# Normalising an attention output: two TensorE transposes replaced by 32 by 32 block transposes on VectorE

### What is the reference?

```python
def _mha(q, k, v, wq, wk, wv, wo):
    ...
    scores = jnp.einsum('bqhd,bkhd->bhqk', qh, kh) / jnp.sqrt(dh)
    attn = jax.nn.softmax(scores, axis=-1)
    ctx = jnp.einsum('bhqk,bkhd->bqhd', attn, vh).reshape(B, S, d)
    return ctx @ wo
for c in range(6):
    ...
    q = ew[c, 0] * (nodes[in_q] @ We[eq] + be[eq])
    ...
    o = _mha(q, k, v, Wq[c], Wk[c], Wv[c], Wo[c])
    nodes[c] = act_w[c] * o + q
return _layernorm(nodes[5], ln_g, ln_b)
```

### What was edited?

The raw output is transposed from PSUM by VectorE in 32 by 32 blocks, which puts features and sum of each head side by side in one row for each token, into space that the causal mask held in the first layer. VectorE takes the reciprocals of the sums, multiplies, and transposes the 128 by 256 result back in blocks. The order of features that comes out is another one, so the rows of the output weights are loaded in that order. The six TensorE transposes of a step, the copy of the raw output and ScalarE's copy of the second transpose are gone. The copy of the row maxima (`copy_rows`) moves from VectorE to ScalarE, the projection is issued ahead of `project_v` and its result is copied in the same slot, VectorE's third pair of maxima is taken apart around the second transpose, and on GpSimd the last layernorm's offset is added in another slot and the store comes after `split`.

```diff
-            def copy_raw(d):
-                dve.wait_ge(B["pv_ok"], d.n + 1)
...
-                dve.tensor_copy(raw, bank[OUT][:, :]).then_inc(B["raw_ok"].sem, 1)
...
+            def normalise(d):
+                blocks = outT.rearrange("p (g b w) -> p g b w", g=2, w=VW)
                 dve.wait_ge(B["pv_ok"], d.n + 1)
+                dve.transpose(outT, bank[OUT][:, :]).then_inc(B["outT_ok"].sem, 1)
+                dve.wait_ge(B["outT_ok"].sem, B["outT_ok"].at(d.n))
+                dve.reciprocal(rec.rearrange("p (g b) -> p g b", g=2), blocks[:, :, :, DH]).then_inc(B["rec_ok"].sem, 1)
+                dve.wait_ge(B["rec_ok"].sem, B["rec_ok"].at(d.n))
+                dve.tensor_tensor(ctxc.rearrange("p (b g d) -> p b g d", g=2, d=DH), blocks[:, :, :, 0:DH],
+                                  rec.rearrange("p (g b) -> p g b", g=2).unsqueeze(3).to_broadcast([P, 2, T // VW, DH]), ALU.mult)\
+                    .then_inc(B["ctxc_ok"].sem, 1)
+            def transpose_back(d):
+                if d.n > 0:
+                    dve.wait_ge(B["node_ps"].sem, B["node_ps"].at(d.n - 1))
+                dve.wait_ge(B["ctxc_ok"].sem, B["ctxc_ok"].at(d.n))
+                dve.transpose(ctxT, ctxc).then_inc(B["ctxT_ok"].sem, 1)
...
 VectorE, phase:
                     maxes(s, 1)
-                if m is not None:
-                    copy_rows(m)
-                if d is not None:
-                    copy_raw(d)
                 if d is not None:
                     normalise(d)
+                if s is not None:
+                    maxes(s, 2, (0,))
+                if d is not None:
+                    transpose_back(d)
...
-                    maxes(s, 2)
+                    maxes(s, 2, (1,))
                     maxes(s, 3)
...
 ScalarE, phase:
-                if z is not None and not z.last:
-                    copy_node(z)
                 if x is not None:
                     exps(x, 0)
...
+                if m is not None:
+                    copy_rows(m)
...
-                if d is not None:
-                    copy_ctxT(d)
                 if x is not None:
                     exps(x, 3)
+                if d is not None and not d.last:
+                    copy_node(d)
...
 TensorE, phase:
-                if d is not None:
-                    transpose_raw(d)
                 if a is not None:
                     project_qk(a)
-                if d is not None:
-                    transpose_ctx(d)
                 burst((3,), (3,))
...
+                if d is not None:
+                    project(d)
                 if m is not None:
                     project_v(m, a)
-                if d is not None:
-                    project(d)
```

More of the change, by code:

```diff
@@ L145, in build @@
         head_mask = cst[0:QK, C_HEAD:C_HEAD + GH]
+        outT = cst[:, C_MASK:C_MASK + 2 * T]
         sign_col = cst[:, C_SIGN:C_SIGN + 1]
@@ L258, in build @@
         probT = [carve(KT * H, T) for _ in range(2)]
-        raw = carve(2 * T)
         rec = carve(KT * H)
-        ctxc = carve(KT, D)
+        ctxc = carve(T)
         ctxT = carve(T)
@@ L287, in chain @@
             return {e: Event(one, k + 1, len(events)) for k, e in enumerate(events)}
-        L = names("x_first x_half x_in const_in wa_in gk_in wo_in mlp_in cols_in nodew_in scal_in ln_in")
+        L = names("x_first x_half x_in const_in wa_in gk_in wo_in mlp_in cols_in nodew_in wout_in scal_in ln_in")
         S = names("wa_ok we_t we_c fold_ps fold_ok be_c "
@@ L300, in build @@
         B = names("qk_ps v_ps2 qk_ok hi_ok lo_ok vals_ok s_ps max_ok mhi_ok mrest_ok mmid_ok mlo_ok mt_ps mt_ok x_ps exp_ok pv_ok "
-                  "node_ok vones out_ok out_stored last_stored")
+                  "node_ok vones off_ok out_ok out_stored last_stored")
         A.update(chain("ln1", "bn1 mv1 ve_ok rl ra rb rc rstd1_ok"))
@@ L307, in build @@
         B.update(chain("fin", "frl fra frb frc frd fr_ok fnb_ok fyn_ok"))
-        B.update(chain("fout", "fg_ok fb_ok"))
+        B.update(chain("fout", "fg_ok"))
         A.update(chain("logsig", "zb_ok za_ok e_ok l_ok gl_ok"))
@@ L314, in build @@
         S.update(chain("bias", "bias_ps bias_c bo_ps bo_ok bias_f nb_b nb_ps"))
-        B.update(chain("ctx", "raw_ok rawT_ps rec_ok ctxc_ok ctxT_ps ctxT_ok node_ps"))
+        B.update(chain("ctx", "outT_ok rec_ok ctxc_ok ctxT_ok node_ps"))
         a_ps = [sem(f"a_ps{t}") for t in range(TPI)]
@@ L450, in final_scale @@
             eng.wait_ge(B["fg_ok"].sem, B["fg_ok"].at(f))
-            eng.tensor_tensor(fyn, fyn, lng[:, 1:2, :].to_broadcast([P, KT, D]), ALU.add).then_inc(B["fb_ok"].sem, 1)
-            eng.wait_ge(B["fb_ok"].sem, B["fb_ok"].at(f))
             eng.tensor_tensor(tiles, fyn, tiles, ALU.add).then_inc(B["out_ok"], 1)
@@ L478, in _ @@
             sp.dma_start(xall[:, TILES // 2:, :], x_d[:, TILES // 2:, :]).then_inc(L["x_in"], 16)
+            for h in range(H):
+                at = VW * (h % GCOL) + DH * (h // GCOL)
+                sp.dma_start(w_out[at:at + DH, :, :], a["L0_ffn_Wo"][:, DH * h:DH * h + DH, :].rearrange("c d n -> d c n")).then_inc(L["wout_in"], 16)
             def stack(a):
@@ L582, in split, with last_offset @@
                     .then_inc(B["lo_ok"], 1)
+            def last_offset(z):
+                tiles = xall[:, ds(z.f * KT, KT), :]
+                pool.wait_ge(A["xn2_ok"], ITERS)
+                pool.tensor_tensor(tiles, tiles, lng[:, 1:2, :].to_broadcast([P, KT, D]), ALU.add).then_inc(B["off_ok"], 1)
             def split_maxima(m):
@@ L610, in stack_heads @@
                 pool.wait_ge(L["scal_in"], 32)
+                pool.wait_ge(L["wout_in"], 16 * H)
                 for c in range(NODES):
                     pool.tensor_tensor(w_res[:, c, :], we_raw[:, GRAPH[c]["e"][0], :], scal[:, 3 * c:3 * c + 1].to_broadcast([P, D]), ALU.mult)
-                    n = pool.tensor_tensor(w_out[:, c, :], wo_raw[:, c, :], scal[:, 18 + c:19 + c].to_broadcast([P, D]), ALU.mult)
+                    n = pool.tensor_tensor(w_out[:, c, :], w_out[:, c, :], scal[:, 18 + c:19 + c].to_broadcast([P, D]), ALU.mult)
                 n.then_inc(S["scaled_ok"], 1)
@@ L635, in phase @@
                 if v is not None and v.last and v.n < STEPS - 1:
+                    pool.wait_ge(B["off_ok"], v.f + 1)
                     final_scale(pool, v)
+                if z is not None and z.c == 3:
+                    last_offset(z)
+                if a is not None:
+                    split(a)
+                if v is not None and v.last and v.n < STEPS - 1:
                     pool.wait_ge(B["out_ok"], v.f + 1)
                     pool.dma_start(out_d[v.f], xall[:, v.f * KT:v.f * KT + KT, :]).then_inc(B["out_stored"], 16)
-                if a is not None:
-                    split(a)
             pool.wait_ge(L["ln_in"], 32)
@@ L809, in copy_vals, with copy_rows @@
                 act.activation(v[:, :, :, 0:DH], bank[IN][:, 0:T].rearrange("p (k h d) -> p k h d", k=KT, h=H), ACT.Copy).then_inc(B["vals_ok"], 1)
-            def copy_ctxT(d):
-                act.wait_ge(B["ctxT_ps"].sem, B["ctxT_ps"].at(d.n))
-                act.activation(ctxT, bank[OUT][:, 0:T], ACT.Copy).then_inc(B["ctxT_ok"].sem, 1)
+            def copy_rows(m):
+                act.wait_ge(B["mt_ps"], m.n + 1)
+                old = at_slot(m.n, 2)
+                if old is not None:
+                    act.wait_ge(m_in[old.n % 2], 32 * old.uses(2))
+                act.activation(mrows[m.n % 2][:, :], bank[IN][0:MCOLS, 0:P].bitcast(BF16), ACT.Copy).then_inc(B["mt_ok"], 1)
             def final_rows(z):
@@ L1109, in last_bias, with maxes @@
                 dve.tensor_copy(nb5[:, :], bank[6][:, 256:256 + D]).then_inc(S["prep_d"], 1)
-            def maxes(s, k):
+            def maxes(s, k, halves=(0, 1)):
                 qt, g = unit(k)
-                for e in range(2):
+                for e in halves:
                     dve.wait_ge(B["s_ps"], s.n * UNITS + 2 * k + e + 1)
@@ L1122, in maxes @@
                                       negate=True).then_inc(B["max_ok"], 1)
-            def copy_raw(d):
+            def normalise(d):
+                blocks = outT.rearrange("p (g b w) -> p g b w", g=2, w=VW)
                 dve.wait_ge(B["pv_ok"], d.n + 1)
-                if d.n > 0:
-                    dve.wait_ge(B["rawT_ps"].sem, B["rawT_ps"].at(d.n - 1))
-                dve.tensor_copy(raw, bank[OUT][:, :]).then_inc(B["raw_ok"].sem, 1)
[L1131 to L1148, removed]
+                dve.transpose(outT, bank[OUT][:, :]).then_inc(B["outT_ok"].sem, 1)
+                dve.wait_ge(B["outT_ok"].sem, B["outT_ok"].at(d.n))
+                dve.reciprocal(rec.rearrange("p (g b) -> p g b", g=2), blocks[:, :, :, DH]).then_inc(B["rec_ok"].sem, 1)
+                dve.wait_ge(B["rec_ok"].sem, B["rec_ok"].at(d.n))
+                dve.tensor_tensor(ctxc.rearrange("p (b g d) -> p g b d", g=2, d=DH), blocks[:, :, :, 0:DH],
```

(12 more changed lines are left out.)

### What did one profiled run look like?

How to read it: one execution, slowest core, us unless ns; L and a number is a source line. 1 busy time by engine, 2 the same in 40 slices (tenths; PEclk the granted TensorE clock), 3 DMA queues, 4 the chain that set the end, 5 groups by cost and what they waited for, 6 DMA issues and landing times.

```text
span 1109.5 us, 28104 instructions
## 1 busy us (share of the span) xinstructions
PE 1052.3 (95%) x10281; PEld 741.3 (67%) x10281; DVE 816.8 (74%) x1792; ACT 727.1 (66%) x1605; POOL 448.0 (40%) x884
## 2 busy tenths in 40 slices
PE   8888999988999999999999999999999999999984
PEld 4765655545776677777777777677777777777762
DVE  5457777766788877777777788777777777777873
ACT  3346666652676767776776677767776776777674
POOL 3422232333333333343343378833433343333366
PEclk9889999998999999999999999999999999999997
DMA  9000000015765666666766766676667667666630
GB/s 233 3 1 1 1 0 0 1 27 69 103 92 89 94 96 100 91 97 98 98 88 103 98 98 107 111 98 98 89 100 99 95 90 100 102 90 99 98 50 29
DMA packets 83549, 87.02 MB, mean 78 GB/s; under 512 B 11482, under 2 KB 69342, under 8 KB 83422
## 3 DMA queue, kind: packets, MB, share of 16 engines
q1 hardware_dynamic: 81774, 83.17, 50.0%
q0 software_dynamic: 848, 2.11, 0.8%
q10 hardware_dynamic: 800, 0.05, 0.0%
HBM read 6.51 MB, written 2.10 MB: 8 GB/s over the span
## 4 chain that ended last, share of the span: by engine, by line
PE 76%; DVE 9%; POOL 4%; issue 4%; ACT 4%; DMA 1%; SPq 1%; DVEq 0%; ACTq 0%; POOLq 0%
PE bank L1212 67%; PE bank L1575 5%; PE bank L1582 3%; DVE region L1121 1%; DVE region L1053 1%; DMA mst<-mrows 1%; SPq L493 1%; PE bank L1548 1%; DVE region L937 1%; POOL hl L578 1%; DVE region L1048 1%; POOL hl L581 1%; ACT region L771 1%; DVE region L1041 1%; DVE region L1000 0%
## 5 line engine op out<-in xcount | busy, mean ns | idle before, releaser
L1121 DVE TENSOR_REDUCE region<-bank 128x2 f32<-128x512 f32 x768 | 483.6, 683 | 98.0 <-PE bank L1212 87.7
L795 ACT ACTIVATE region<-bank 128x512 f32<-128x512 f32 x768 | 407.0, 599 | 191.9 <-PE bank L1212 185.8
L1212 PE MATMUL bank<-st 48*128 48x256 f32 x3072 | 307.9, 325 | 4.2 <-DVE region L1121 4.2
L578 POOL TENSOR_TENSOR hl<-qk,one_col 128x512 fp32r<-128x512 f32 x96 | 100.0, 1042 | 435.9 <-ACT qk L760 435.7
L1212 PEld LDWEIGHTS bank<-st 48*128 48x128 f32 x3072 | 242.5, 189 | 17.8 <-DVE region L1121 4.6
L1212 PE MATMUL bank<-region 128*32 128x256 f32 (+3 forms) x3554 | 250.0, 378 | 1.8 <-DVE region L1155 0.6
L1212 PEld LDWEIGHTS bank<-region 128*32 128x32 f32 (+2 forms) x3554 | 131.5, 117 | 84.5 <-issue 16.3
L1212 PE MATMUL bank<-mst,ones 64*128 64x512 bf16 x768 | 150.0, 387 | 2.7 <-DMA mst<-mrows 2.7
L581 POOL TENSOR_TENSOR hl<-qk,hl 128x512 fp32r<-128x512 f32 x96 | 122.2, 1273 | 7.5
L1143 DVE RECIPROCAL region<-bank 128x16 f32<-128x16 f32 x96 | 24.7, 257 | 75.0 <-PE bank L1575 75.0
L1212 PEld LDWEIGHTS bank<-mst,ones 64*128 64x128 bf16 x768 | 36.9, 93 | 62.7 <-issue 38.5
(11 more groups left out here) (195 smaller groups left out, 1444.6 us busy)
## 6 DMA issues: line engine op xcount, KB each, us to landing
st<-hl SPq DMA_DIRECT2D x576, 128.0 KB, 4.6
mst<-mrows SPq DMA_DIRECT2D x192, 6.0 KB
out<-xall POOLq DMA_DIRECT2D x15, 128.0 KB, 2.3
xall<-in_L_attn_hidden_states SPq DMA_DIRECT2D x1, 768.0 KB, 8.5
cst<-in_constants SPq DMA_DIRECT2D x1, 514.5 KB, 4.0
xT<-in_L_ffn_Wq SPq DMA_DIRECT2D x1, 384.0 KB
xT<-in_L_ffn_Wk SPq DMA_DIRECT2D x1, 384.0 KB
xT<-in_L_ffn_Wv SPq DMA_DIRECT2D x1, 384.0 KB
```

Of the source, the lines that this page charges most:

```text
L578: pool.tensor_tensor(to[:, 0::2, :], qk[a.n % 2], one_col[:, :].unsqueeze(2).to_broadcast([P, 2, T]), ALU.mult)\
L795: act.activation(to, x_bank(x, k, e)[:, :].rearrange("p (j q) -> p j q", j=2), ACT.Exp).then_inc(B["exp_ok"], 1)
L1121: dve.tensor_reduce(mx[s.n % 2][:, to:to + 2], s_bank(s, k, e)[:, :].rearrange("p (j k) -> p j k", j=2), AX_X, ALU.max, negate=True).then_ ...
L1212: return pe.matmul(o, w, x, start=start, stop=stop, skip_group_check=skip)
```

### What were the times without the change?

| | |
|---|---|
| median of 3 runs | 1111.68 us |
| profiled execution: time, span | 1111.26 us, 1109.5 us |
| busy in the span: PE, DVE, ACT, POOL | 95%, 74%, 66%, 40% |
| chain that ended last, by engine | PE 76%, DVE 9%, POOL 4%, issue 4%, ACT 4% |
| node slots | 96; 59 of them in the 500 us from 400 to 900, so 8.47 us each |
| mean granted TensorE clock | 0.982 of full speed |

### Did it help?

The kernel now needs 3.3% less time.

The changed kernel takes 1076.04 us (median of four runs, 1070.53 to 1076.23) against 1111.51 us for the kernel before, one run more than in the table above: ratio 0.967, with a 95% interval from 0.964 to 0.971. The profiled execution is the fastest of the four, 1070.53 us with a span of 1068.3 us.

A forecast was written before the change was run, and what follows sets the result against it. TensorE bounds the node slots; removing 0.87 us from each gives a floor of about 1028 us. The query and key round trip allows 7.8 to 7.9 us slots, keeping some 58 us: 1054 us, range 1030 to 1088 us.

The forecast's parts named there:

- TensorE was the bound, and the six transposes are worth 0.87 us a slot: Node slots: TensorE busy 99.83 of 100 us; four raw-output transposes hold it 0.50 us, two of the context 0.37 us.
- That all of it stays until the next bound: Node slots: everything taken off TensorE's queue is on the path until something else takes over; 96 slots make 84 us.
- ScalarE loses work: Node slots: ScalarE, with 28 us in 100 to spare, gets less work from the change; no size given.
- VectorE fits in: Node slots: VectorE's 6.4 busy us a slot become about 6.6, which fits into 7.6 us, except in 16 slots.
- the copy's rate for the block transposes: VectorE: a 0.67 us copy becomes a same-size transpose; the 128 by 256 transpose is estimated at 0.4 us.
- the way to the slower side: VectorE's PSUM block transpose takes two to three times the copy's time; slot 8.6 us, 1125 us; chance of slower 0.09.
- 16 slots, those with the last layernorm's sums: Slots that also hold the last layernorm's sums: VectorE's work does not fit there, so they stay over 8 us.
- The round trip of query and key as the next floor: Projection, copy, split, six DMA issues (3.9 to 4.9 us), maxima's two, due two slots later: shortest slot about 7.8 us.

### Why was the prediction right, and where it was too hopeful?

**The main cause.** A slot is one step of the pipelined loop, and TensorE bounded it. Taking six transposes off TensorE brought the kernel from 1111.5 to 1076.0 us and the shortest slot from 8.45 to 7.80 us, but nearly 30 us of the gain are lost to one DMA round trip: SyncE copies query and key into a stack with six DMAs, and the row maxima, which TensorE needs at the start of a slot, come behind them with two more. With only four of the six stack DMAs the kernel takes 1046.6 us, TensorE is busy 100 us of 100, and the wait is gone. In the full kernel TensorE's matmuls wait 23.6 us for the maxima (2.7 us before), and the maxima's DMA and SyncE's issues are 27% of the chain that ended last (2% before).

**TensorE was the bound, and the six transposes are worth 0.87 us a slot: right.** Before, the four transposes of the raw output held TensorE from 619.80 to 620.30 and the two of the context from 621.34 to 621.71. After, the stretch from the start of the query and key projection to the burst of score matmuls behind it is what remains of the 1.91 us between 619.80 and 621.71: 1.06 us (610.07 to 611.13), 0.85 us less.

**That all of it stays until the next bound: missed by 0.19 us a slot.** The shortest slot fell by 0.65 us, from 8.45 to 7.80 us. TensorE now comes to a score bank in the burst behind that projection before ScalarE has read it: the burst's stretch grew from 0.79 us (621.71 to 622.50) to 0.98 us (603.34 to 604.32). With four stack DMAs and exponentials of half the width the shortest slot is 7.61 us and the time 16.9 us less than with four stack DMAs alone. In the kernel before, the burst's last matmuls and the group behind them read:

```profile
621.75 0.82 PE L1212 MATMUL bank<-st 48*128 48x256 f32 x8
622.50 0.71 PE L1212 MATMUL bank<-w_fold,region 128*128 128x128 f32 x4
```

The prediction had said "ScalarE loses work" and stopped there; ScalarE's place in TensorE's order counted, not its sum.

**VectorE fits in: right, but not for the long slots.** The prediction took the copy's rate for the block transposes, and they took 705 ns for 128 by 512 (the copy 669 ns) and 434 ns for 128 by 256 (0.4 us was the estimate). The Trainium skill, page "Vector Engine (DVE) Microarchitecture Reference", section "The reshape front-end and per-opcode configuration", says of the transpose mode that it is "Pipelined to sustain one element per cycle per lane", and the trace agrees in so far as the transpose takes 5% more than the copy of the same shape. So the way to the slower side, a transpose of two to three times the copy's time, did not happen. With every maximum taken over half of the keys VectorE was busy 54.8 us in 100 in place of 80.3, and the time was 1071.7 us, a ratio inside the changed kernel's interval. The prediction also said that VectorE would keep 16 slots, those with the last layernorm's sums, over 8 us. That failed: with four stack DMAs the sums' slots of the second group of sequences took 7.83 us, and so did the first three of the first group. Only the eight slots from 629 to 694 us took 8.10 to 8.17 us, three of them without sums. In these TensorE waited 0.6 us for the maxima that GpSimd splits behind its issue of a store.

**The round trip of query and key as the next floor: the right mechanism, its size too small.** The prediction put the trip's floor at 7.8 us, 7.8 to 7.9 us on average, and 58 us of gain; the mean slot measured is 8.16 us (8.51 us before), and the gain 35.5 us. That the shortest slot came out at 7.80 us is luck: with four stack DMAs, a shorter trip, the slots are 7.79 us all the same, so TensorE's own work and its wait for ScalarE set that number and not the trip. The prediction gave the stack's issues a duration and only named the maxima's two DMAs behind them. These take 1.5 us of issue and then 1.6 to 3.3 us until TensorE goes on. In the kernel before the maxima were ready 3.6 us after the start of a slot:

```profile
624.01 0.39 PE L1212 MATMUL bank<-mst,ones 64*128 64x512 bf16 x2
...
627.31 0.27 DVE L1137 COPY mrows<-bank 24x256 bf16<-24x256 bf16 x1
```

That left 4.9 us of a slot of 8.45 us. In the changed kernel they are ready after 3.5 us (605.82 to 609.28), which leaves 4.3 us of a slot of 7.80 us. In the 47 slots between 400 and 900 us in which TensorE waited 0.2 us or more for them, 4.4 to 5.2 us passed from maxima ready to TensorE. Leaving out the maxima's DMAs alone gave 1058.4 us, 12 us more than four stack DMAs, since the stack itself then came late in some slots (slots of 7.79 and about 8.05 us in turn). The same left out of the kernel before changed nothing (1111.7 us), so this cost exists only for the faster slot.

**The sum.** 93 slots of 0.87 us are 81 us. Off this go 16.9 us for ScalarE's bank and 29.5 us for the round trip, each the difference between two runs that leave work out; 34.6 us are left, and 35.5 us were measured. The time, 1076.0 us, lies inside the range of 1030 to 1088 us, 22 us above the value forecast.

**What stays open.** SyncE's order of issue alone is not why the maxima are late. In 30 of the 47 late slots it held them for 0.5 us or less, and TensorE went on 2.7 to 3.3 us after the end of their issue; in 16 it held them for 0.9 to 1.8 us, and 1.6 to 2.1 us followed. With the maxima's DMAs issued by GpSimd, thus not behind the stack in order, the kernel took 1120.8 us and they landed 3.7 us after issue in the median, up to 5.7 us. That the stack's transfers delay them on the DMA engines fits (91% busy behind the issue in one of the 30, 35% in one of the 16), but no run shows it apart from the order of issue: fewer stack DMAs relieve both, and an issue from ScalarE was not tried. Nor is it shown why six stack DMAs take 3.9 us to issue in some slots and 5.0 in others.

### What carries over to other kernels?

When work comes off the bounding engine, add up every round trip that spans a fixed number of stages (here projection, copy, split, issue of six DMAs, issue and landing of two more) and divide by the stages: that is the next floor. Count in it the issue of the last small transfer and its landing while the large ones before it are still under way. Then look at each place where the faster engine picks up a buffer, because an engine with time to spare in total can still be late there. A 32 by 32 block transpose on VectorE cost 5% more than a copy here, so where a copy out of PSUM is needed anyway and the block order can be absorbed in the weights, transposes on TensorE can be saved at little cost.

### What was unexpected of the hardware?

The same two small DMAs of 6 KB, issued by GpSimd beside SyncE's stream of 128 KB ones, took 1.7 to 5.7 us from issue to landing, and the kernel was 45 us slower than with the same DMAs behind the stream in SyncE's own order (1120.8 against 1076.0 us). Some 14 us of this fall in seven slots in which TensorE waited 1.6 to 2.1 us for another step of GpSimd, its split of the maxima. The copy of the 24 by 256 row maxima takes 372 ns on ScalarE where it took 269 ns on VectorE.
